# Side products of TensorE: their readers one slot later, the linear map and the similarity units one slot earlier

### What is the reference?

```python
# block 0: similarity mixing
xn  = xf / max(norm(xf, channels), 1e-8)
sim = relu(einsum('bcq,bck->bqk', xn, xn)) ** 2
t   = conv_w @ xf + conv_b
x   = x + einsum('bqk,bck->bcq', sim, t)
# block 1: deformable 3x3 convolution
offset, m, ad = conv3x3(x; w_p), sigmoid(conv3x3(x; w_m)), 1 - sigmoid(conv3x3(x; w_ad))
p     = grid + offset + 2 * ad * step            # 9 positions for each pixel
x_off = sum of 4 corners: g_corner(p) * x_pad[corner(p)]   # gathered, bilinear
x     = x + conv(x_off * (m * 2 * (2 * ad - 1)); w_conv, stride 3)
```

### What was edited?

ScalarE's copies of the transposed pixels move from slots 9, 10, 11 to 10, 11, 12, the prediction's bias from 11 to 12 and its sigmoid from 12 to 13, while TensorE's products for them stay. TensorE's transposes of the inverse norms move from 14, 15 to 13, 14, while ScalarE's copies stay. The linear map, the pixel norms, the scaled copies and all similarity units move one slot earlier. The group sums of a slot move from ahead of the turned sums of slot g to right behind those of slot g-1. On VectorE the mean steps follow two places earlier, the residual additions six places later, and the positions start six places later, with the first ten in ten successive places and the others in every second one.

```diff
 
 NU = 2 * NT
-FIRST_UNIT = 7
-POSITIONS_AT = 13 * 3 * GROUP
+FIRST_UNIT = 6
+POSITIONS_AT = 13 * 3 * GROUP + 6
 NORM_VECTOR = ["stats0", "stats1", "aggr", "mean", "spread", "power", "vareps", "bits", "guess", "check1", "root1",
...
                 if "B" in stages:
                     if g == 8:
                         pad(m, 1 - par)
-                    if g in (9, 10, 11):
-                        copy_pixels(m, g - 9)
-                    if g == 11:
+                    if g in (10, 11, 12):
+                        copy_pixels(m, g - 10)
+                    if g == 12:
                         act.wait_ge(weights_loaded, WEIGHTS)
                         act.wait_ge(b_tensor, after(B_TENSOR, "conv", m))
                         nc.scalar.activation(pred[:], side[:, 0:CHUNK], ACT.Identity,
                                              bias=bpred[:, 0:1]).then_inc(b_scalar, 1)
-                    if g == 12:
+                    if g == 13:
                         act.wait_ge(b_tensor, after(B_TENSOR, "predT", m))
                         nc.scalar.activation(by_chunk(sig[:]), predT[:, :, :, 2 * TAPS:NPRED],
                                              ACT.Sigmoid).then_inc(b_scalar, 1)
...
                         normalize(n, par)
                     if g == 4:
                         square(n, par)
-                    if g == 6:
+                    if g == 5:
                         scale_t(n)
                     if g in (14, 15):
                         inverse_row(n, g - 14)
...
             def norm_step(g, k, at):
-                return {at: {5: "mean", 7: "spread", 9: "power"},
+                return {at: {3: "mean", 5: "spread", 7: "power"},
                         at + 1: dict(zip(range(3, 12), NORM_VECTOR[6:15])),
                         at + 2: {0: "rstd", 1: "offset"}}.get(g, {}).get(k)
...
             def x1_stats(n, par, h):
                 dve.wait_ge(x1_made, 2 * n + h + 1)
                 nc.vector.bn_stats(b_stats[:, h, :], x1[:, par, HALF * h:HALF * (h + 1)]).then_inc(b_vector, 1)
+
+            def position_step(at):
+
+                return at if at < 10 else 10 + (at - 11) // 2 if at % 2 else None
             def taps(t):
                 return t.rearrange("p t (a k) -> p t a k", k=KS)
...
             def slot(i, par, g, k, stages):
                 n, m = i + 2, i + 1
-                if "D" in stages and (g, k) == (1, 3):
+                if "D" in stages and (g, k) == (1, 9):
                     add_residual(i - 1, 1 - par, 1)
-                if "C" in stages and (g, k) == (10, 3):
+                if "C" in stages and (g, k) == (10, 9):
                     add_residual(i, par, 0)
                 if "N" in stages:
                     if g == 0 and k in (0, 1):
...
                     if norm_step(g, k, 1):
                         group_norm(1, norm_step(g, k, 1), norm_vector, NORM_VECTOR, norm_tensor, NORM_TENSOR, n)
                 if "B" in stages:
+                    if (g, k) == (4, 10):
+                        scale_mix(m, 1)
                     if (g, k) == (5, 3):
-                        scale_mix(m, 1)
-                    if (g, k) == (5, 5):
                         add_input(m, 1 - par, 1)
-                    if (g, k) == (5, 8):
+                    if (g, k) == (5, 6):
                         x1_stats(m, 1 - par, 1)
-                    if (g, k) == (5, 10):
+                    if (g, k) == (5, 9):
                         dve.wait_ge(b_vector, after(B_VECTOR, "stats1", m))
                         dve.sem_inc(stats_admitted, 1)
                         nc.vector.bn_aggr(mv[:, 0, :], b_stats[:]).then_inc(b_vector, 1)
                     if norm_step(g, k, 6):
                         group_norm(0, norm_step(g, k, 6), b_vector, B_VECTOR, b_tensor, B_TENSOR, m)
-                    if k % 2 == 0:
-                        positions(m, 1 - par, (3 * GROUP * g + k - POSITIONS_AT) // 2)
+                    positions(m, 1 - par, position_step(3 * GROUP * g + k - POSITIONS_AT))
                 if "A" in stages:
-                    if (g, k) == (6, 0):
+                    if (g, k) == (5, 0):
                         dve.wait_ge(norms_made, n + 1)
                         nc.vector.tensor_scalar(norm2[:], small[:, 8:8 + NT], NORM_EPS ** 2, None,
                                                 ALU.max).then_inc(scales_vector, 1)
-                    if (g, k) == (6, 2):
+                    if (g, k) == (5, 1):
                         dve.wait_ge(scales_vector, after(SCALES_VECTOR, "floor2", n))
                         need(dve, row_made, 2 * n)
                         nc.vector.reciprocal(inv2[:], norm2[:]).then_inc(scales_vector, 1)
-                    if (g, k) == (16, 3):
+                    if (g, k) == (15, 4):
                         scale_mix(n, 0)
-                    if (g, k) == (17, 1):
+                    if (g, k) == (16, 5):
                         add_input(n, par, 0)
-                    if (g, k) == (17, 5):
+                    if (g, k) == (17, 3):
                         x1_stats(n, par, 0)
             def body(i, par, stages, load):
...
                             padded_rows[:, r0:r0 + 8, k % KS:k % KS + W], start=(k == 0), stop=(k == TAPS - 1))
                 return last
-            def slot(i, par, g, stages):
+            def sums(i, g, stages):
                 n, m = i + 2, i + 1
-
-                if "B" in stages:
-                    mix_last(m, NG + g)
-                if "A" in stages:
-                    mix_last(n, g)
                 if "N" in stages:
-                    if g == 1:
+                    if g == 0:
                         pe.wait_ge(norm_vector, after(NORM_VECTOR, "aggr", n))
                         need(pe, row_copied, 2 * n)
                         group_sum(2, mv[:, 1, 0:1], norm_tensor)
-                    if g == 2:
+                    if g == 1:
                         pe.wait_ge(norm_vector, after(NORM_VECTOR, "power", n))
                         group_sum(2, spread[:, 1:2], norm_tensor)
                 if "B" in stages:
-                    if g == 6:
+                    if g == 5:
                         pe.wait_ge(b_vector, after(B_VECTOR, "aggr", m))
                         pe.wait_ge(row_copied, 2 * m + 2)
                         if "A" in stages:
...
                         elif i < 0:
                             pe.wait_ge(norm_vector, after(NORM_VECTOR, "vareps", n))
                         group_sum(0, mv[:, 0, 0:1], b_tensor)
-                    if g == 7:
+                    if g == 6:
                         pe.wait_ge(b_vector, after(B_VECTOR, "power", m))
                         group_sum(0, spread[:, 0:1], b_tensor)
+
+            def slot(i, par, g, stages):
+                n, m = i + 2, i + 1
+
+                if "B" in stages:
+                    mix_last(m, NG + g)
+                if "A" in stages:
+                    mix_last(n, g)
+                if "B" in stages:
                     if g == 9:
                         pe.wait_ge(b_scalar, after(B_SCALAR, "normed", m))
                         turn_pixels(m, 0)
...
                                                        pred[:, s * P:(s + 1) * P], ident[:])
                         last.then_inc(b_tensor, 1)
                 if "A" in stages:
-                    if g == 4:
+                    if g == 3:
                         need(pe, b_scalar, after(B_SCALAR, "pred", n - 2 if "B" in stages else n - 1))
                         linear(n, par, 1)
-                    if g == 5:
+                    if g == 4:
                         if "B" not in stages:
                             need(pe, b_vector, after(B_VECTOR, "p0", n - 1))
                         pixel_norms(n)
                         need(pe, relu_made, NU * n)
                         linear(n, par, 0)
-                    if g in (14, 15):
-                        h = g - 14
+                    if g in (13, 14):
+                        h = g - 13
                         pe.wait_ge(scales_vector, after(SCALES_VECTOR, "inverse", n))
                         if h == 0 and "B" in stages:
                             pe.wait_ge(b_vector, after(B_VECTOR, "p0", m))
...
                     slot(i, par, g, stages)
                     if "C" in stages:
                         turn(i, g)
+                    sums(i, g, stages)
                     gram_next(i, par, g, stages)
                     if g >= 1 and "C" in stages:
                         convolve(i, g - 1)
```

### What does the profiler show before the change?

The page is one execution under the profiler, slowest core; times in us unless marked ns, Lnnn a source line. Parts: engine busy times, 40 slices in busy tenths (PEclk is TensorE's granted clock), DMA queues, the critical chain, the costliest instruction groups (busy, mean ns, idle before and its releaser), DMA issues.

```text
span 3102.1 us, 52425 instructions
## 1 busy us (share of the span) xinstructions
PE 2566.0 (83%) x10240; PEld 1297.5 (42%) x10240; DVE 2245.4 (72%) x8933; ACT 1868.6 (60%) x4482; POOL 2191.9 (71%) x2311
## 2 busy tenths in 40 slices
PE   7788888888888888888888888888888888888855
PEld 3444444444444434444434444434444444444322
DVE  2477768777777767768777777777767777688776
ACT  3566656666665656656666565666656666566633
POOL 0667776777677676776777777677776777767776
PEclk9999889999998989988999998999989998899965
DMA  1777777878777787877878877788877878778886
GB/s 30 219 222 243 247 232 230 252 242 252 241 237 236 240 249 237 255 225 234 249 241 254 250 220 245 231 249 249 250 219 235 248 245 248 230 228 251 250 248 184
DMA packets 366825, 725.05 MB, mean 234 GB/s; under 512 B 41933, under 2 KB 206694, under 8 KB 366566
## 3 DMA queue, kind: packets, MB, share of 16 engines
q0 software_dynamic: 184320, 604.13, 64.2%
q1 hardware_dynamic: 182246, 118.67, 12.5%
HBM read 621.83 MB, written 100.81 MB: 233 GB/s over the span
## 4 chain that ended last, share of the span: by engine, by line
PE 52%; DVE 23%; issue 13%; ACT 6%; DMA 2%; POOL 2%; DVEq 2%; ACTq 0%; POOLq 0%
PE gramian L700 13%; PE conv L671 12%; PE acc L710 10%; DVE partial L643 9%; PE turned L663 7%; DVE summed L643 5%; PE side L733 4%; ACT partial L312 3%; ACT relu L325 2%; DMA patch<-patches,idx 2%; POOL patch L293 2%; PE small L725 1%; DVE check L455 1%; PE side L683 1%; DVE a_stats L591 1%
## 5 line engine op out<-in xcount | busy, mean ns | idle before, releaser
L293 POOL DMA_INDIRECT patch<-patches,idx x2304 | 2191.2, 951 | 895.1 <-issue 574.4
L643 DVE SCALAR_TENSOR_TENSOR partial<-patch,weight,partial 128x128 f32<-128x128 f32 x4608 | 1345.5, 347 | 579.0 <-ACT partial L312 572.4
L663 PE MATMUL turned<-ident,summed 128*128 128x128 f32 x2304 | 587.7, 325 | 480.5 <-DVE summed L643 453.9
L312 ACT ACTIVATE partial<-patch,weight 128x128 f32<-128x128 f32 x2304 | 709.3, 356 | 135.3 <-DMA patch<-patches,idx 97.3
L671 PE MATMUL conv<-sample,wconv 128*128 128x512 f32 x1152 | 696.6, 691 | 0.0
L663 PEld LDWEIGHTS turned<-ident,summed 128*128 128x128 f32 x2304 | 314.7, 145 | 885.4 <-DVE summed L643 625.3
L643 DVE SCALAR_TENSOR_TENSOR summed<-patch,weight,partial 128x128 f32<-128x128 f32 x2304 | 678.7, 338 | 0.1
L320 ACT ACTIVATE sample<-turned 128x512 f32<-128x512 f32 x576 | 339.9, 590 | 561.0 <-PE turned L663 558.4
L700 PE MATMUL gramian<-xg 128*128 128x512 f32 x1024 | 620.1, 691 | 25.8 <-ACT relu L325 21.8
L710 PE MATMUL acc<-sim,tT 128*128 128x512 f32 x1024 | 548.2, 618 | 5.2 <-ACT sim L328 2.7
L325 ACT ACTIVATE relu<-gramian 128x512 f32<-128x512 f32 x512 | 304.0, 594 | 116.9 <-PE gramian L700 113.4
(11 more groups left out here) (80 smaller groups left out, 1468.9 us busy)
## 6 DMA issues: line engine op xcount, KB each, us to landing
patches<-xT SPq DMA_DIRECT2D x128, 640.0 KB
patch<-patches,idx POOLq DMA_INDIRECT x2304, 3.7
x_in<-x_dram SPq DMA_DIRECT2D x32, 512.0 KB, 5.5
out_dram<-result SPq DMA_DIRECT2D x64, 256.0 KB, 3.9
wconv<-w_conv_dram SPq DMA_DIRECT2D x1, 576.0 KB, 3.8
wpred<-w_pred_dram SPq DMA_DIRECT2D x1, 135.0 KB, 2.8
grid<-grid_dram SPq DMA_DIRECT2D x1, 72.0 KB, 2.7
shift<-shift_dram SPq DMA_DIRECT2D x1, 72.0 KB, 2.5
```

The lines of the kernel that those rows point to most:

```text
L293: nc.gpsimd.indirect_dma_start(patch[:, g % RING, j, :], None, tables[par], bass.IndirectOffsetOnAxis(ap=idx[:, par, col:col + 1], axis=0) ...
L312: last = nc.scalar.activation(partial[:, g % 2, j, :], patch[:, g % RING, j, 0:P], ACT.Copy, scale=weight[:, par, 0, col:col + 1])
L643: nc.vector.scalar_tensor_tensor(out=summed[:, g % SUMS, j, :] if c == 3 else partial[:, g % 2, j, :], in0=patch[:, g % RING, j, c * P:(c ...
L663: last = nc.tensor.transpose(turned[:, j * P:(j + 1) * P], summed[:, g % SUMS, j, :], ident[:])
```

### What were the times without the change?

| what | value |
|---|---|
| median of 3 runs | 3096.24 us |
| profiled execution, its own time | 3103.99 us |
| its span in the profile | 3102.1 us |
| mean granted TensorE clock | 0.903 of full speed |
| PE busy | 2566.0 us (83%) |
| VectorE busy | 2245.4 us (72%) |
| GpSimd busy | 2191.9 us (71%) |
| ScalarE busy | 1868.6 us (60%) |
| chain that ended last | PE 52%, DVE 23%, issue 13%, ACT 6%, DMA 2%, POOL 2% |
| a gather in the timeline, 1564 to 1662 us | 0.95 us, and 0.30 us to the next: 1.25 us from start to start |

### What did the forecast say?

The prediction took GpSimd's gathers as the floor, near 2980 us; the other engines' 6 us an image exceed the 3.6 GpSimd leaves, and two thirds of its 115 us, about 76, give 3020 us, range 2985 to 3085.

### Did it help?

The kernel now needs 2.5% less time.

The changed kernel takes 3016.28 us (median of 4 runs, 3010.2 to 3018.69) where the one before takes 3097.69 us (median of the 4 runs beside it). The ratio is 0.9746, 95% interval 0.9726 to 0.9766: faster by some 80 us. The profiled execution has a span of 3008.4 us (3102.1 before).

A forecast was written before the change was run, and what follows sets the result against it.

The forecast's parts named there:

- The limit before: GpSimd against the other engines: the others are the slower side, and GpSimd waits about 115 us for them.
- The limit after: GpSimd's gathers: they should become the limit after the change, with a floor near 2980 us.
- Which waits pay: VectorE and ScalarE: most of VectorE's waits and perhaps a quarter of ScalarE's count, about 6 us an image.
- The sums: VectorE's 104.1 us of waiting for the sums of the variance: most of it counts, as its sums release TensorE.
- The residual addition: VectorE's 60.3 us of waiting for the convolution ahead of the residual: most of it counts.
- ScalarE's copies: ScalarE's waits ahead of xT copies (175.4 us) and inverse rows (116.6 us): perhaps a quarter counts.
- New waits: Waits the change itself brings: small, with the pixel norms now following the square within one slot.
- The share of the cap: GpSimd's 115 us: two thirds come back, about 76 us, since the last xT copy lies a slot later.
- the strongest way to the other side: Last xT copy's later slot, about 5 us, delays table and gathers: half lost gives about 3174 us; slower 0.08.

### Why the prediction of 3020 us held, and which of its steps did not

**The main cause.** Before the change VectorE stood still 104.1 us for the variance sums that TensorE made only after its gramian, convolution and mixing products. With the sums issued ahead of those products that wait is 1.8 us, and the time falls by 80 us, to within some 27 us of the pace of GpSimd's gathers. With the group sums and the mean steps that go with them moved, and nothing else, the kernel took 3025.15 us against 3093.56 us beside it: 68 us of the gain. How much of the 68 us came by TensorE's higher granted clock (0.926 in that run, 0.903 in the kernel before), and not by the order itself, was not measured apart.

**The limit before: right.** The prediction held that the other engines, not the gathers, set the pace, and that GpSimd waited some 115 us for them. With 64 of the 2304 gathers left out the kernel before took the same time (ratio 1.0011, 0.9988 to 1.0035); GpSimd only idled 75 us longer.

**The limit after: right.** It held that the gathers become the limit and cap the gain. With the same 64 gathers left out the changed kernel took 2969.27 us, 47 us less. Beyond its steady distance of 1.25 us from gather to gather and its wait for the first table, GpSimd waited 115 us before and 27 us after; ScalarE's waiting for gathers rose from 97.3 to 532.7 us.

**Which waits pay: half right.** The step counted most of VectorE's two waits, 5 us an image.

- The sums: right. By the starts of ScalarE's copies of the turned sums, in means over images 2 to 28, the steps from slot 1 to 2 and 2 to 3 went from 6.75 and 4.98 us to 4.44 and 4.33 with the sums alone moved, and those from slot 6 to 7 and 7 to 8 from 5.76 and 4.72 to 4.67 and 4.33. That is 4.4 us an image in these four steps, more than the 3.4 of the rows (104.1 / 31). The whole image got shorter by only 2.4 us (93.7 to 91.3), while other steps grew by 2.0; at 1.25 us for a gather the 72 of an image take 90 us.
- The residual addition: wrong as a term of its own. Its 60.3 us of waiting lay ahead of the wait for the mean's sum, on the same engine and for the same stretch of TensorE. Moved alone it made the kernel slower by 53 us (3146.81 us), because the copy of the mean then waited 83.4 us instead of 7.5, the variance 124.7 instead of 104.1, and the addition's own 0.69 us came behind. What it adds to the sums is not clear of the noise (ratio 0.9735 for both against 0.9784 for the sums alone, with intervals that overlap).
- ScalarE's copies: the step that failed. A quarter of their waits was counted, some 2 us an image or 70 us, although the reason beside it, that TensorE is full where the xT copies wait, speaks for none. TensorE is full there (15.00 of 15 us busy from 1565 to 1580 us of the kernel before). With these copies a slot later, TensorE's transposes for the inverse rows a slot earlier and the positions later, and nothing else moved, there was no gain clear of the noise (3088.79 us; ratio 0.998, 0.9951 to 1.001). The waits vanished from the rows (292 to 5 us) and came back as waits of VectorE for the convolution and of ScalarE for gathers. And with the sums, the mean steps and the residual additions alone moved, where those waits stay at 302 us, the kernel took 3016.33 us, the whole gain.

The failed step did not show in the time, because the cap hid it: the sums alone nearly fill what GpSimd leaves.

**New waits: not small, but without cost.** The pixel norms, which the prediction named, are small (22 us on TensorE). The inverse rows and the normalized image, which it did not name, keep TensorE waiting 105 us. With the sums, the mean steps and the residual additions alone moved these are 6 us, and the time is the same.

**The share of the cap: near in size, wrong in its reason.** Two thirds of 115 us were counted, for fear that the later xT copy would delay the table. By the medians 81 us came back, seven tenths, and in the two profiled executions 89 of the 115. The reason did not occur: from the copy to the first gather there are 20 us in the image shown, 19 before, and GpSimd is still at the last gathers of the image ahead for nearly all of it. Its waits for the table fell from 39 to 1 us beside the first one, so the strongest way to the other side did not occur either. The longest waits that are left (8.8, 2.5 and 1.8 us) end with VectorE's products, which free the patch buffers. That two thirds came so near is therefore luck.

The Trainium skill, Perfetto Trace Analysis, Identifying the Most-Contended Engine, calls occupancy a fair measure of how close VectorE, ScalarE and GpSimd are to roofline, and has the engine with the highest occupancy optimized first. Here the measurement says otherwise: GpSimd's busy share is 71% before and 73% after, below VectorE's 75% after, while leaving out 64 gathers shortens the changed kernel by 47 us. The 0.30 us between two gathers is not counted as busy, but is paid for every one.

### What carries over to other kernels?

A one-column product placed behind three large ones made its reader wait for the large ones, 104.1 us in all here; placed ahead of them, 1.8 us. So put the small product that another engine waits for ahead of the large ones that nobody waits for yet. A wait in the rows is not worth its size by itself: 60.3 us taken away alone made this kernel slower, and 292 us on ScalarE were worth nothing clear of the noise. Ask which wait stands next on the same engine for the same producer, and move that one first or both together. Before counting gains, take the pace of the engine behind (count times the distance from start to start, not its busy share) as the floor.

### What did the runs show of the hardware?

TensorE's products are slower behind an idle stretch. In the kernel before, TensorE idled 3.45 us ahead of the turned sums of slot 0 of one image, and in the stretch after that the mean granted clock was 0.59, between the two levels of 1.2 and 2.4 GHz. Windows of the kernel before, ahead of these turned sums, from them on, and a slot later (us; busy us of PE, PEld, DVE, ACT and POOL with counts; granted TensorE clock, DMA share, GB/s):

```profile
1516.00:1522.00 6.00, 3.29 (x9) 1.27 (x8) 3.30 (x12) 4.00 (x11) 4.48 (x6) 0.97 0.75 214
1522.00:1530.00 8.00, 6.26 (x12) 3.03 (x12) 4.68 (x18) 2.96 (x7) 6.17 (x7) 0.59 0.74 214
1530.00:1537.00 7.00, 4.76 (x15) 2.35 (x15) 4.91 (x25) 2.95 (x7) 5.17 (x7) 1.00 0.82 246
```

There the two records of a convolution took 1.92 us together and a slot later, at full clock, 1.02. So the products ahead of the sum took nearly twice as long just where VectorE waited for it. With the residual additions moved alone the low stretch reaches into the next slot (0.61, then 0.76). In one image of the changed kernel TensorE idled 0.88 us ahead of the turned sums of slot 0, and ran at full clock before and after:

```profile
1552.00:1558.00 6.00, 5.39 (x14) 1.94 (x13) 5.86 (x21) 4.29 (x9) 4.73 (x5) 1.00 0.74 214
1558.00:1563.00 5.00, 4.40 (x14) 2.11 (x14) 4.64 (x19) 3.07 (x7) 3.79 (x4) 1.00 0.71 208
```

This is no single case. Of the 574 convolutions whose two records stand together in the timeline of the kernel before, 111 took over 1.6 us: 3 of the 348 ahead of whose turned sums TensorE had idled under 1 us, and 108 of the other 226. With the residual additions moved alone there are 137 slow ones, with the sums and mean steps alone 75, with both 58, and in the changed kernel 75. TensorE's busy time for the same 10240 matmuls goes the same way: 2566 us before, then, in this order, 2607, 2523, 2504 and 2517 us. So a wait of VectorE that holds up TensorE can come back as slower products and a longer wait; that it does is argued from these counts, and how much of the gain is this clock was not measured apart. The mean clock does not order the times: 0.936 with the sums and the additions moved and 0.919 with the whole change, at the same time.

A gather's record is not its landing. Its busy time stays at 951 ns, but from issue to landing the gathers took 3.7 us in the median, and 7.3 us in the window from 1522 to 1534 us of the changed kernel, where the table of the next image is written. The Trainium skill, Perfetto Trace Analysis, DMA Instruction — SWDGE (GPSIMD), says that the record ends when the descriptors are made and not when the data has moved; the trace agrees, with 0.95 beside 3.7 us. At the end of that stretch one first product of ScalarE waits 5.4 us for its gather (seen in both images from 1500 to 1690 us), and from slot 12 to 13, by the starts of ScalarE's copies of the turned sums, it takes 8.06 us in the mean over images 2 to 28, 4.75 before. GpSimd's gathers stay 1.25 us apart there but for one (1.43).
